# Low-rank weight halves side by side in two passes, and a new order of scaling and gate products, in a quantized feed-forward part

### Which function is being tuned?

```python
def _layernorm(x, axis=-1, eps=1e-05):
    m = jnp.mean(x, axis=axis, keepdims=True)
    v = jnp.var(x, axis=axis, keepdims=True)
    return (x - m) / jnp.sqrt(v + eps)
...
    def _L0_ffn_ref(x, gate_q, gate_scale, gate_A, gate_B, up_q, up_scale, up_A, up_B, down_q, down_scale, down_A, down_B):
...
        H = 512
        I = 1376
        R = 32
        NLEV = 16
        Q_ZERO = 7.5
        Q_STEP = 0.005
        LR_SCALE = 0.02

        def _qlinear(x, q, scale, A, Bm):
            w = (q.astype(jnp.float32) - Q_ZERO) * (scale * Q_STEP)[:, None]
            y = jnp.einsum('bsh,oh->bso', x, w)
            return y + LR_SCALE * (x @ A @ Bm)
        g = _qlinear(x, gate_q, gate_scale, gate_A, gate_B)
        u = _qlinear(x, up_q, up_scale, up_A, up_B)
        h = jax.nn.silu(g) * u
        return _qlinear(h, down_q, down_scale, down_A, down_B)
...
    x = L0_attn_x
    xn = _layernorm(x, axis=-1)
    x = x + _L0_attn_ref(xn) + _L0_ffn_ref(xn)
    xn = _layernorm(x, axis=-1)
    x = x + _L1_attn_ref(xn) + _L1_ffn_ref(xn)
    return x
```

### What does the change do?

The high and the low half of each A matrix now stand side by side in the columns of one fp16 tensor (after a factor of 64, which is divided out later), so that one matmul makes both products in different rows of the result; the passes with the low half of A go. The low-rank stacks become 128 rows high: ScalarE takes over 64 rows from PSUM and copies 32 of them once more, and VectorE forms the last 32. In the down projection VectorE scales the product of a tile before it adds up the tile ahead of it. In blocks 1 to 3 TensorE's order becomes up 0, gate 0, gate 1, low products 0, up 1, low products 1, and so on.

```diff
-R3 = 3 * RANK
+A2 = 2 * RANK
+A_SCALE = 64.0
...
-    GU_COLS = KT * 4 * RANK
-    A_COLS = GU_COLS + OT0 * R3
+    GU_COLS = KT * 2 * A2
+    A_COLS = GU_COLS + OT0 * A2
...
@@ -388,12 +388,16 @@
     assert OT0 * BLK // 2 == 2 * INT0P
     g, u, s = sb("g0", [P, 2, BLK]), sb("u0", [P, 2, BLK]), sb("s0", [P, 2, BLK])
 
-    stack = [sb("xa_gate", [R3, BLK], F16), sb("xa_up", [P, BLK], F16), sb("xa_down", [R3, BLK], F16)]
-    stack_rows = [(slice(0, 2 * RANK), slice(0, RANK), slice(2 * RANK, R3)),
-                  (slice(2 * RANK, P), slice(2 * RANK, R3), slice(RANK, 2 * RANK)),
-                  (slice(0, R3), slice(2 * RANK, R3), slice(2 * RANK, R3))]
+    stack = [sb(name, [P, BLK], F16) for name in ("xa_gate", "xa_up", "xa_down")]
+
+    def rows(main, low, again, rest):
+        return dict(main=main, low=low, again=again, rest=rest, own=slice(main.start, low.stop))
+
+    QUARTERS = [slice(n * RANK, (n + 1) * RANK) for n in range(P // RANK)]
+    stack_rows = [rows(*QUARTERS), rows(*QUARTERS[2:], *QUARTERS[:2]), rows(*QUARTERS)]
     scaled = s
     w1_stage = sb("w1_stage", [P, 2, W1_CHUNK])
+    den, att = sb("den0", [P, 2, TPB, QD]), sb("att0", [P, TPB, QD])
...
+                view = staged(i, (dst.stop - dst.start) // 2)
+                src = view.rearrange("p (n r) -> p n r", r=RANK)
+                parts = w0["A"][:, dst].rearrange("p (n two r) -> p n two r", two=2, r=RANK)
+                nc.gpsimd.tensor_scalar(view, view, A_SCALE, 1.0, ALU.mult, ALU.mult).then_inc(split_step, 1)
+                pool.wait_ge(split_step, steps[0] + 1)
+                nc.gpsimd.tensor_copy(parts[:, :, 0, :], src).then_inc(split_step, 1)
+                steps[0] += 2
+                pool.wait_ge(split_step, steps[0])
+                nc.gpsimd.tensor_tensor(parts[:, :, 1, :], src, parts[:, :, 0, :], ALU.subtract).then_inc(chunk_done, 1)
+            else:
+
                 view = staged(i, dst.stop - dst.start)
-                nc.gpsimd.tensor_copy(w0["A_hi"][:, dst], view).then_inc(split_step, 1)
-                steps[0] += 1
-                pool.wait_ge(split_step, steps[0])
-                nc.gpsimd.tensor_tensor(w0["A_lo"][:, dst], view, w0["A_hi"][:, dst], ALU.subtract).then_inc(chunk_done, 1)
-            else:
-
-                view = staged(i, dst.stop - dst.start, R3)
-                mid = slice(RANK, 2 * RANK)
+                again = stack_rows[2]["again"]
                 pool.wait_ge(chunk_done, i)
                 nc.gpsimd.tensor_scalar(view, view, LRB, 1.0, ALU.mult, ALU.mult).then_inc(split_step, 1)
                 pool.wait_ge(split_step, steps[0] + 1)
-                nc.gpsimd.tensor_copy(w0["B"][0:R3, dst], view).then_inc(split_step, 1)
+                nc.gpsimd.tensor_copy(w0["B"][:, dst], view).then_inc(split_step, 1)
                 steps[0] += 2
                 pool.wait_ge(split_step, steps[0])
-                nc.gpsimd.tensor_tensor(w0["B"][mid, dst], view[mid, :], w0["B"][mid, dst],
+                nc.gpsimd.tensor_tensor(w0["B"][again, dst], view[again, :], w0["B"][again, dst],
                                         ALU.subtract).then_inc(chunk_done, 1)
                 pool.wait_ge(chunk_done, i + 1)
 
...
@@ -568,8 +576,10 @@
             wait(act, xa_done, 2 * j + (2 if i == 2 else 1))
 
             wait(act, (gl_done, ul_done, dl_done)[i], (OT0, OT0, TPB)[i] * j)
-            rows = stack_rows[i][0]
-            nc.scalar.activation(stack[i][rows], bank[b][rows], ACT.Copy, scale=LR).then_inc(stack_hi, 1)
+            own, main, again = (stack_rows[i][part] for part in ("own", "main", "again"))
+            nc.scalar.activation(stack[i][own], bank[b][own], ACT.Copy, scale=LR).then_inc(stack_hi, 1)
+            wait(act, stack_hi, 6 * j + 2 * i + 1)
+            nc.scalar.activation(stack[i][again], stack[i][main], ACT.Copy).then_inc(stack_hi, 1)
 
         norm.act_sqrt(act, 0)
         norm.act_rows(act, 0, 0)
@@ -613,9 +623,9 @@
 
     def vector(dve):
         def stack_part(j, i, b):
-            wait(dve, stack_hi, 3 * j + i + 1)
-            _, src, lo = stack_rows[i]
-            nc.vector.scalar_tensor_tensor(stack[i][lo], bank[b][src], LR, stack[i][src],
+            wait(dve, stack_hi, 6 * j + 2 * i + 1)
+            main, rest = stack_rows[i]["main"], stack_rows[i]["rest"]
+            nc.vector.scalar_tensor_tensor(stack[i][rest], bank[b][main], LR, stack[i][main],
                                            ALU.mult, ALU.subtract).then_inc(stack_done, 1)
 
         def project_qkv_weights():
@@ -650,20 +660,17 @@
             dve.wait_ge(att_step, 4)
             nc.vector.tensor_tensor(smax[:], sext[:, 0], sext[:, 1], ALU.max).then_inc(att_step, 1)
 
-        nc.vector.memset(B_stage[R3:P, 0:INT0P], 0.0).then_inc(B_step, 1)
-        nc.vector.memset(B_stage[0:RANK, INT0P:2 * INT0P], 0.0).then_inc(B_step, 1)
-        nc.vector.memset(stack[1][0:RANK, :], 0.0).then_inc(B_step, 1)
         norm.dve_moments(dve, 0, loaded=x0_in)
         norm.dve_factors(dve, 0)
         for i in range(TPB):
             norm.dve_lo(dve, 0, i)
 
-        dve.wait_ge(B_in, 16 * 6)
-        dve.wait_ge(B_step, 3)
+        dve.wait_ge(B_in, 16 * 8)
         B = w0["B"]
         nc.vector.tensor_scalar(B[:, 0:2 * INT0P], B_stage, LRB, None, ALU.mult).then_inc(B_step, 1)
-        dve.wait_ge(B_step, 4)
-        for rows, cols in ((slice(RANK, 2 * RANK), slice(0, INT0P)), (slice(R3, P), slice(INT0P, 2 * INT0P))):
+        dve.wait_ge(B_step, 1)
+        for i, cols in enumerate((slice(0, INT0P), slice(INT0P, 2 * INT0P))):
+            rows = stack_rows[i]["again"]
             nc.vector.scalar_tensor_tensor(B[rows, cols], B_stage[rows, cols], LRB, B[rows, cols], ALU.mult,
                                            ALU.subtract).then_inc(B_step, 1)
 
@@ -711,7 +718,18 @@
             if first:
                 score_maxima()
             stack_part(j, 2, HA)
+
+            def scaled_main(i):
+                wait(dve, dm_done, TPB * j + i + 1)
+                if i >= 2:
+                    dve.wait_ge(x_done, TPB * j + i - 1)
+                nc.vector.tensor_tensor(scaled[:, i % 2, :], bank[OUT_MAIN[i % 2]][:], w0["down_scale"][:],
+                                        ALU.mult).then_inc(scaled_done, 1)
+
+            scaled_main(0)
             for i in range(TPB):
+                if i + 1 < TPB:
+                    scaled_main(i + 1)
                 if i == 1:
 
                     wait(dve, exp_done, j + 1)
@@ -727,9 +745,6 @@
                     nc.vector.tensor_tensor(att[:], att[:], den[:, 1], ALU.mult).then_inc(att_done, 1)
                 x = x_sb[:, ds(j * TPB + i, 1), :].rearrange("p a d -> p (a d)")
                 n = TPB * j + i + 1
-                wait(dve, dm_done, n)
-                nc.vector.tensor_tensor(scaled[:, i % 2, :], bank[OUT_MAIN[i % 2]][:], w0["down_scale"][:],
-                                        ALU.mult).then_inc(scaled_done, 1)
                 wait(dve, dl_done, n)
                 nc.vector.scalar_tensor_tensor(x, bank[OUT_LOW[i % 2]][:], UNDO, x, ALU.mult, ALU.add).then_inc(xl_done, 1)
                 wait(dve, xl_done, n)
...
@@ -768,14 +783,14 @@
             tok = ds(j * BLK, BLK)
             xh = [xnT_hi[:, k, tok] for k in range(KT)]
             xl = [xnT_lo[:, k, tok] for k in range(KT)]
-            Ah, Al = w0["A_hi"], w0["A_lo"]
+            A = w0["A"]
             if first:
                 pe.wait_ge(chunk_done, A_READY)
             wait(pe, scaled_done, TPB * j - 1 if not first else 0)
-            split_products(bank[XA][:], [p for k in range(KT) for p in passes(
-                Ah[:, k * P:(k + 1) * P], Al[:, k * P:(k + 1) * P], xh[k], xl[k])]).then_inc(xa_done, 1)
-            for o in range(OT0):
-                rows = slice(o * P, (o + 1) * P)
+            split_products(bank[XA][:], [(A[:, k * P:(k + 1) * P], a) for k in range(KT)
+                                         for a in (xh[k], xl[k])]).then_inc(xa_done, 1)
+
+            def gate_main(o):
                 if o == 0:
                     wait(pe, scaled_done, TPB * j)
                 if o == 1:
@@ -783,24 +798,41 @@
                 if first and o % 2 == 0:
                     pe.wait_ge(chunk_done, GATE_READY[o // 2])
                 wait(pe, gs_done, upto(j, o - 2))
-                split_products(bank[o % 2][:], [(w0["gate"][:, k, rows], a) for k in range(KT)
+                split_products(bank[o % 2][:], [(w0["gate"][:, k, o * P:(o + 1) * P], a) for k in range(KT)
                                                 for a in (xh[k], xl[k])]).then_inc(gm_done, 1)
-                n, _, tiles = inserted(j, o)
+
+            def up_main(o):
                 if first and o % 2 == 0:
                     pe.wait_ge(chunk_done, UP_READY[o // 2])
                 wait(pe, us_done, upto(j, o - 2))
-                split_products(bank[2 + o % 2][:], [(w0["up"][:, k, rows], a) for k in range(KT)
```

(53 more changed lines are left out.)

### What does the profiler show before the change?

How to read it: one execution, slowest core, us unless ns; L and a number is a source line. 1 busy time by engine, 2 the same in 40 slices (tenths; PEclk the granted TensorE clock), 3 DMA queues, 4 the chain that set the end, 5 groups by cost and what they waited for, 6 DMA issues and landing times.

```text
span 2420.6 us, 49657 instructions
## 1 busy us (share of the span) xinstructions
PE 2351.2 (97%) x15265; PEld 1263.2 (52%) x15564; DVE 1795.5 (74%) x3028; ACT 1443.7 (60%) x2475; POOL 1517.6 (63%) x1304
## 2 busy tenths in 40 slices
PE   6999999999999999999999999999999999999996
PEld 3544444444555555555555555555555555555553
DVE  8677664656777777777777777777777777777777
ACT  6355433224766666666666666666666666666663
POOL 3344335675777776676666666777766666666653
PEclk9999999999999999999999999999999999999998
DMA  8001010001322222222222222222222222222233
GB/s 261 20 26 30 23 30 1 26 17 45 80 62 68 69 64 66 63 67 60 60 65 64 64 64 60 60 68 64 68 64 66 66 63 60 61 63 64 65 89 122
DMA packets 347493, 151.18 MB, mean 62 GB/s; under 512 B 296096, under 2 KB 317600, under 8 KB 346944
## 3 DMA queue, kind: packets, MB, share of 16 engines
q1 hardware_dynamic: 345344, 146.52, 24.6%
q10 hardware_dynamic: 2112, 4.19, 0.5%
HBM read 75.13 MB, written 8.40 MB: 35 GB/s over the span
## 4 chain that ended last, share of the span: by engine, by line
PE 92%; DVE 4%; issue 2%; ACT 1%; SPq 0%; DMA 0%; DVEq 0%; POOL 0%; ACTq 0%; POOLq 0%
PE bank L2066 46%; PE bank L2058 26%; PE bank L1235 6%; PE bank L746 4%; PE bank L1289 3%; PE bank L831 3%; PE bank L817 1%; PE bank L278 0%; DVE s L708 0%; DVE stats L245 0%; PE bank L803 0%; DVE xnT_lo L290 0%; PE bank L805 0%; DVE region L245 0%; DVE u L698 0%
## 5 line engine op out<-in xcount | busy, mean ns | idle before, releaser
L2066 PE MATMUL bank<-xnT_hi,w_lo 128*128 128x512 f16 x1024 | 388.1, 379 | 6.6
L1920 DVE TENSOR_TENSOR y_sum<-bank,y_sum 128x512 f32<-128x512 f32 x488 | 328.3, 683 | 89.3 <-PE bank L2058 89.3
L2058 PE MATMUL bank<-ow_hi,x_sb 128*128 128x512 f16 x1024 | 387.2, 379 | 5.9 <-DVE x_sb L1911 2.2
L1552 POOL TENSOR_TENSOR region<-region 128x512 bf16<-128x512 f32 x128 | 162.2, 1267 | 365.8 <-ACT region L1675 365.8
L2066 PE MATMUL bank<-xnT_hi,w_hi 128*128 128x512 f16 x1024 | 388.1, 379 | 1.8 <-DVE region L1850 1.4
L2066 PE MATMUL bank<-xnT_lo,w_hi 128*128 128x512 bf16 x898 | 340.3, 379 | 0.0
L2066 PE MATMUL bank<-xsum_hi,w_lo 128*128 128x512 f16 x768 | 291.1, 379 | 5.0
L2066 PE MATMUL bank<-xsum_hi,w_hi 128*128 128x512 f16 x768 | 291.1, 379 | 0.5 <-ACT gate L1646 0.3
L905 POOL TENSOR_TENSOR w_lo<-w_stage,w_hi 128x1792 bf16<-128x1792 f32 x64 | 229.8, 3591 | 77.8 <-ACT w_hi L901 77.6
L2066 PE MATMUL bank<-xsum_lo,w_hi 128*128 128x512 bf16 x673 | 255.1, 379 | 0.0
L1646 ACT ACTIVATE region<-bank 128x512 f32<-128x512 f32 x256 | 152.7, 597 | 157.9 <-PE bank L2066 157.9
(11 more groups left out here) (258 smaller groups left out, 5860.4 us busy)
## 6 DMA issues: line engine op xcount, KB each, us to landing
w_stage<-proj_w_dram SPq DMA_DIRECT2D x128, 256.0 KB, 2.8
ow_stage<-out_w_dram SPq DMA_DIRECT2D x32, 256.5 KB, 2.7
w_stage<-w_dram SPq DMA_DIRECT2D x24, 224.0 KB, 2.6
x_spill<-x_sb SPq DMA_DIRECT2D x4, 1024.0 KB, 4.0
x_sb<-x_dram SPq DMA_DIRECT2D x3, 1024.0 KB, 11.3
region<-gate_q_dram SPq DMA_DIRECT2D x5, 512.0 KB, 9.9
region<-up_q_dram SPq DMA_DIRECT2D x5, 512.0 KB, 9.3
region<-down_q_dram SPq DMA_DIRECT2D x5, 512.0 KB, 4.6
```

The costliest lines, as they stand in the source:

```text
L1552: nc.gpsimd.tensor_tensor(k_lo[:, b, half(n)], k_f[:, half(n)], k_hi[:, b, half(n)], ALU.subtract).then_inc(k_lo_done, 1)
L1920: nc.vector.tensor_tensor(yt, bank[C_BANK[n % 2]][:], yt, ALU.add).then_inc(y_done, 1)
L2058: mm = nc.tensor.matmul(out, w, a, start=start and n == 0, stop=stop and n == len(pairs) - 1)
L2066: mm = nc.tensor.matmul(out[:], w, a, start=n == 0 and not onto, stop=n == len(pairs) - 1, skip_group_check=onto)
```

### What were the times without the change?

| What | Before |
| --- | --- |
| measured time, median of 3 | 2422.1 us |
| time of the profiled execution | 2422.42 us |
| its span in the profile | 2420.6 us |
| TensorE busy (share of the span) | 2351.2 us (97%) |
| VectorE busy | 1795.5 us (74%) |
| ScalarE busy | 1443.7 us (60%) |
| GpSimd busy | 1517.6 us (63%) |
| busy from 20 to 60 us: TensorE, VectorE | 35.04 us, 38.69 us |
| busy from 60 to 120 us: TensorE, VectorE | 58.11 us, 39.25 us |
| busy from 300 to 360 us: TensorE, VectorE | 59.19 us, 39.89 us |
| TensorE's matmuls of L746 waiting for VectorE's scaling of L731 | 4.1 us, 3 times, longest 1.4 us |
| granted TensorE clock, mean | 0.995 |

### What happened to the run time?

The edit hardly moved the run time (-0.49%).

The changed kernel takes 2410.6 us (median of four runs, 2408.44 to 2411.07) against 2422.29 us before, a ratio of 0.9951 with a 95% interval from 0.9938 to 0.9963. It is 11.7 us faster; 16.7 us had been forecast. The profiled execution of the changed kernel has a span of 2408.8 us, 11.8 us less than before.

What follows compares the result with a forecast made beforehand. The prediction took TensorE to bound the first feed-forward part and all later phases. It summed 9.5 + 2.6 + 0.5 + 4.7 - 0.6 = 16.7 us saved, forecasting 2405.5 us, range 2401 to 2411.

Steps and rivals of the forecast that it cites:

- the saving reached the end: Phases after the first feed-forward part: all are bound by TensorE as well, so the saving should reach the end.
- Pricing a matmul by the distance of starts: First feed-forward part: removed matmuls count 0.22 us each, not 379 ns; 44 in the down projection give 9.5 us.
- The wait at the boundary: Three block boundaries: first gate matmul waits about 1.6 us for scaling behind the attention reduction; new order saves 4.7 us.
- The step that failed most: Block 0: four first-projection matmuls counted at only 0.5 us, VectorE being busy there; its down-projection matmuls at 0.216 us each.
- The prediction's terms: Blocks: 9.5 us down projection, 2.6 us later first projections, 4.7 us boundary waits, less 0.6 us for stacks.
- The wait for the low-rank stacks: Block boundaries: stacks ready near 271.2 us as today, TensorE there at about 271.2, not 271.9; 0.2 us each given back.
- The way to the other side: Four blocks: ScalarE copies and later denominator reduction make TensorE wait some 5 us each, about 2426 us; slower, chance 0.02.

### Why was the prediction right in direction and 5 us too large?

The forecast was 2405.5 us, in a range from 2401 to 2411. The measured 2410.6 us lie inside it by 0.4 us only, and the slowest of the four runs (2411.07 us) does not.

**The main cause of the gain.** The kernel became 11.7 us faster because each of the three loop blocks fell from 76.9 to 73.15 us, 11.2 us together. With the two passes alone, in the old order, a loop block took 75.2 us; so the passes bring 1.7 us of a block and the new order (the earlier scaling on VectorE and the new order of products on TensorE together) 2.0 us on top of them. Behind the four blocks the profiles differ by 0.6 us only, so the saving reached the end, as the prediction said. Block 0 brought nothing: block 1 started at 110.55 us before and at 110.52 us after.

**Pricing a matmul by the distance of starts was right.** The prediction counted a removed matmul at 0.216 us, the distance between two starts, and not at the 0.379 us listed. With a third pass put back a loop block took 75.7 us, 2.6 us more for 15 matmuls, that is 0.17 us each; two waits of 0.65 us together vanished there, and with these added it is the 0.216 us.

**The wait at the boundary was right in kind.** The prediction said that the first gate product of a block waits for a scaling on VectorE behind the attention reduction, and that this 1.6 us goes with the new order. It went: the product starts right behind the up product. The two parts don't add up as separate gains, though. With the passes alone the wait grew from 1.4 to 2.3 us: the first gate product started 4.17 us after the block's first matmul in both kernels, since the scaling ends at a time that VectorE sets, and a shorter projection in front of it only lengthens the wait. It took the order to make the shorter projection worth something. Whether VectorE's earlier scaling or TensorE's order does more of this was not tested apart.

**The step that failed most is block 0.** The prediction counted 2.9 us there (2.4 for eleven matmuls of the down projection and 0.5 for the first projection) and priced no load; block 0 gained 0.03 us. The change loads the low-rank B matrices of gate and up as eight copies of 32 rows in place of six, and the slowest of them landed 10.2 us after its issue, where the slowest of the six took 7.3 us before. VectorE waited 4.0 us for it, its preparation of B began at 20.66 us in place of 17.51, and TensorE waited 4.4 us for the first low-rank product. With only six copies loaded, and the other two zeroed, that product started at 24.91 in place of 28.60 us, block 1 at 105.50 in place of 110.52 us, and the kernel took 2406.81 us. So the late load hid 4 (by the times) to 5 us (by the traces), more than the 2.9 us that the forecast had put on block 0. With six copies block 0 is 5.0 us shorter than before, and not all of that comes from the removed passes: between 60 and 62 us the kernel before ran at a granted clock of 0.50, and the changed kernel, with six copies or eight, at 1.00. How late the load comes is also a matter of the execution: in four traces of kernels with eight copies VectorE waited 3.1, 3.9, 4.0 and 5.0 us for it. Of the 5 us between forecast and time, the missing 2.9 us of block 0 are the larger part; the next point, 2.7 us in three blocks, has the rest, less the 0.6 us gained behind them.

**In the loop the size was off by 0.9 us a block.** The prediction's terms come to 4.6 us for a block, and 3.7 were measured. Three things make up the difference. The wait for the low-rank stacks, put at 0.2 us, is 0.41 us. TensorE now reaches the last low half of the hidden features (h_lo) of a block before it is ready and loses 0.24 us (starts at 313.00 and 313.46). And each of the four changes between 64 and 128 columns of weights in the down projection costs about 0.1 us that the prediction didn't have (below). That is 0.2 + 0.24 + 0.4, or about 0.85 us. With GpSimd's attention product held back until the last h_lo is made, that operation took 0.69 us in place of 2.40 and a loop block 72.8 us, 0.35 us less and so a little more than this wait: the second of these is shown by a run; the other two are read from the trace of the changed kernel. The wait for the stacks has a cause there that the prediction hadn't seen. Just ahead of the two stack operations VectorE adds up the last tokens (L752), and in the new order this falls together with GpSimd's additions of the attention part; it takes 1.37 us, where it took 0.79 us before:

```profile
261.06 4.51 POOL L542 TENSOR_TENSOR x_sb<-x_sb,att 128x512 f32 x4 [5.01 <-DVE att L745]
```

```profile
261.28 1.37 DVE L752 TENSOR_TENSOR x_sb<-x_sb,s 128x512 f32 x1
```

At the 0.69 us that an undisturbed one takes (258.02), the stacks would be ready near 263.4 us, ahead of the 263.73 us at which TensorE could use them. That is an estimate from these rows; no run moved GpSimd's additions.

**The way to the other side didn't come.** The feared waits of 5 us a block for the hidden parts and the attention sum didn't appear; the only wait of TensorE for hidden parts in the loop is the 0.24 us for the last h_lo, and it went when GpSimd's product was held back.

### What carries over to other kernels?

When an operand is laid out in more copies, follow its loads to the first instruction that needs them: a few microseconds of landing time at the start can swallow what is saved on the bound engine, and only the wait at that instruction shows it. Price a pipelined matmul by the distance of starts, and price a shorter stage only after asking what its end waits for: time saved in front of a wait that another engine ends is worth nothing until that wait is moved. Every microsecond taken from the bound engine brings it closer to chains that had just been in time, and a new order moves operations of the other engines into overlaps that slow them.

### What did the hardware show that was not expected?

**A change between 64 and 128 columns of weights cost about 0.1 us.** In the changed kernel the first matmul with 64 columns of weights after one with 128 starts 0.31 us later, and so does the first with 128 after one with 64, instead of 0.216 us:

```profile
312.45 0.38 PE L863 MATMUL bank<-w_down,h_lo 128*128 128x512 f16 x1
312.76 0.40 PE L849 MATMUL bank<-h_hi,w_A 128*64 128x512 f16 x1
313.00 0.38 PE L849 MATMUL bank<-h_lo,w_A 128*64 128x512 bf16 x1
313.46 0.40 PE L849 MATMUL bank<-h_hi,w_A 128*64 128x512 f16 x1
313.70 0.38 PE L849 MATMUL bank<-h_lo,w_A 128*64 128x512 bf16 x1
314.01 0.39 PE L863 MATMUL bank<-w_down,h_hi 128*128 128x512 f16 x1
```

Before, with 96 columns, the change cost nothing (0.22 us):

```profile
323.68 0.38 PE L831 MATMUL bank<-w_down,h_lo 128*128 128x512 f16 x1
323.90 0.38 PE L817 MATMUL bank<-h_hi,w_A_hi 128*96 128x512 f16 x1
```

The Trainium skill, page "TensorEngine Tiling (Array Packing)", section "Key Properties", says that a change of the tiling mode drains TensorE. The trace fits that, at about 0.1 us each way, if a matmul with 64 columns of weights changes the mode and one with 96 doesn't; no run shows the mode itself. A variant with 128 columns was not tried.

**A product on GpSimd held up an operation on VectorE.** The same h_lo operation, with both of its inputs in SBUF, takes 2.40 us when it starts 0.07 us behind GpSimd's 1.93 us product, and 0.69 us when that product is held back. The Trainium skill, page "SBUF — State Buffer", section "SBUF: two separate sides", describes a shared port pair that one of the two engines holds for a whole instruction; the trace agrees in the main: h_lo ends 0.54 us after GpSimd's product does, a little less than the 0.69 us that it takes by itself. No run here tests the other direction, VectorE holding up GpSimd.

**TensorE came back slower after a wait.** After the 4.4 us wait in block 0 of the changed kernel its granted clock is 0.50, the lower of the two levels (1.2 in place of 2.4 GHz), from 28.60 to 31.10 us, and matmuls start about 0.43 us apart; with six loads of B and no such wait the clock stays at 1.00 from 24 to 30 us. So the late load costs more than the wait itself: from the first low-rank product to block 1 it is 81.9 us with eight copies and 80.6 us with six.

```profile
28.60:31.10 2.50, 2.50 (x6) 0.87 (x7) 2.46 (x6) 0.00 (x0) 1.06 (x2) 0.50 1.06 375
```
